# Head attention: the row maximum in two row groups, and weighted sums issued in pairs

### Which function is being tuned?

```python
q = (x @ W_q).reshape(Bn, Nn, NUM_HEADS, HEAD_DIM).transpose(0, 2, 1, 3)
...
scores = jnp.einsum('bhnd,bhmd->bhnm', q, k) / np.sqrt(HEAD_DIM).astype(np.float32)
adj = adjacency[None, None, :, :]
scores = jnp.where(adj == 0, -jnp.inf, scores)
attn = jax.nn.softmax(scores, axis=-1)
out = jnp.einsum('bhnm,bhmd->bhnd', attn, v)
```

### What does the change do?

High halves alone now give the maximum's scores: 32 rows for each head, head 0 of a pair in rows 0 to 31 and head 1 in rows 32 to 63 (for that head, the loads place the halves of k in another order). One unit is both heads of a row tile and 512 columns; it writes two banks and has 16 units a chunk instead of 32, one a step. The maximum's ring has two buffers of two banks, and the scores have two banks instead of three. The weighted sums of two steps are issued one behind the other, in odd steps.

```diff
--- before.py
+++ after.py
@@ -918,11 +918,11 @@
     BODY = 2 * STEPS
     CHUNKS = 2 * CH
     RT = T // CH
-    UNITS = 2 * RT * CH
+    UNITS = RT * CH
     TURN = UNITS // 4
     SLOTS = UNITS + 1
     PB, LAG = 4, 3
-    SB, MB = 3, 3
+    SB, MB = 2, 2
     mine = [g for g in range(BODY) if g % 4 == 1]
     with ExitStack() as stack:
         s = Scope(nc, stack, "a1")
@@ -936,7 +936,7 @@
         mshift = s.sb("mshift", [2 * RT, P], F16)
         oe = s.sb("oe", [2 * (HD * 2), 2, BANK])
         sc_ps = s.ps("sc_ps", [P, SB, BANK])
-        mx_ps = s.ps("mx_ps", [P, MB, BANK])
+        mx_ps = s.ps("mx_ps", [P, MB, 2, BANK])
         o_ps = s.ps("o_ps", [P, 2, BANK])
         mbias_early, mbias_loaded, units_ready = s.sem("mbias_early"), s.sem("mbias_loaded"), s.sem("units_ready")
         qk_loaded, v_loaded = [s.sem(f"qk_loaded{u}") for u in range(2)], [s.sem(f"v_loaded{u}") for u in range(2)]
@@ -951,7 +951,7 @@
 
             for a in range(2):
                 head = slice((2 * u + a) * HD, (2 * u + a + 1) * HD)
-                for row, m in ((0, "k_hi"), (1, "k_lo"), (2, "k_hi")):
+                for row, m in ((a, "k_hi"), (1 - a, "k_lo"), (2, "k_hi")):
                     sp.dma_start(ks[u][a][row * HD:(row + 1) * HD, :],
                                  io[m][bass.ds(b, 1), head, :].rearrange("one p n -> p (one n)")).then_inc(qk_loaded[u], 16)
                 for row, m in ((0, "q_hi"), (1, "q_hi"), (2, "q_lo")):
@@ -974,7 +974,11 @@
 
         def of_step(jt):
 
-            return [k for k, n in enumerate(slots(False)) if (TURN if n < 0 else n) // 2 == jt]
+            return [k for k, n in enumerate(slots(False)) if (TURN if n < 0 else n) == jt]
+
+        def ring(k, chunk_parity):
+
+            return (k + chunk_parity) % MB
 
         def place_shift(sp, chunk, u, c):
 
@@ -1037,18 +1041,20 @@
         def _(pe):
             def slot(k, chunk, u, c, first=False):
 
-                n = slots(first)[k]
+                n, buf = slots(first)[k], ring(k, c % 2)
                 if n < 0 and first:
                     return
                 if n < 0:
                     pe.wait_ge(rows_done, chunk)
                 pe.wait_ge(mx_taken, SLOTS * chunk + k + 1)
                 if n < 0:
-                    mm = nc.tensor.transpose(mx_ps[0:2 * RT, k % MB, 0:P], mrow[:], keep["ident"][:])
+                    mm = nc.tensor.transpose(mx_ps[0:2 * RT, buf, 0, 0:P], mrow[:], keep["ident"][:])
                 else:
-                    a, t, kc = n // (RT * CH), RT * c + n // CH % RT, n % CH
-                    mm = nc.tensor.matmul(mx_ps[:, k % MB, :], qs[u][a][0:K, t * P:(t + 1) * P], ks[u][a][0:K, kc * BANK:(kc + 1) * BANK],
-                                          start=True, stop=True)
+                    t, kc = RT * c + n // CH, n % CH
+                    for a in range(2):
+                        hi = slice(a * HD, (a + 1) * HD)
+                        mm = nc.tensor.matmul(mx_ps[:, buf, a, :], qs[u][a][hi, t * P:(t + 1) * P], ks[u][a][hi, kc * BANK:(kc + 1) * BANK],
+                                              start=True, stop=True)
                 mm.then_inc(mx_scored, 1)
 
             def weigh(g, i):
@@ -1092,25 +1098,27 @@
                         pe.wait_ge(qk_loaded[tu], LOADS * (i + on + 1))
                     mine_now = of_step(jt)
                     slot(mine_now[0], CHUNKS * i + g // T + 2, tu, tc)
-                    if g >= LAG:
-                        weigh(g - LAG, i)
+                    if g % 2 == 1:
+                        for due in (g - LAG, g - LAG + 1):
+                            if due >= 0:
+                                weigh(due, i)
                     for k in mine_now[1:]:
                         slot(k, CHUNKS * i + g // T + 2, tu, tc)
-                for g in range(BODY - LAG, BODY):
+                for g in range(BODY - LAG + 1, BODY):
                     weigh(g, i)
 
         @block.vector
         def _(dve):
             def slot(k, chunk, c, parity, masks, first=False):
 
-                n = slots(first)[k]
+                n, buf = slots(first)[k], ring(k, c % 2)
                 if n < 0 and first:
                     return
                 due = SLOTS * chunk + k + 1
                 if n < 0:
                     dve.wait_ge(mx_scored, due)
                     dve.wait_ge(shift_stored, 16 * (chunk - 1))
-                    nc.vector.tensor_scalar(mshift[:], mx_ps[0:2 * RT, k % MB, 0:P], -1.0 / SHIFT_UNIT, None,
+                    nc.vector.tensor_scalar(mshift[:], mx_ps[0:2 * RT, buf, 0, 0:P], -1.0 / SHIFT_UNIT, None,
                                             ALU.mult).then_inc(shift_ready, 1)
                     dve.wait_ge(shift_ready, chunk)
                     dve.sem_inc(mx_taken, 1)
@@ -1119,11 +1127,13 @@
                         dve.compute_val(due)
                     dve.wait_ge(*masks)
                     dve.wait_ge(mx_scored, due)
-                    t, kc = RT * c + n // CH % RT, n % CH
-                    nc.vector.tensor_tensor_reduce(out=mx_ps[:, k % MB, :], in0=mx_ps[:, k % MB, :],
-                                                   in1=mbias[:, t, kc * BANK:(kc + 1) * BANK], scale=1.0, scalar=-3.0e38,
-                                                   op0=ALU.add, op1=ALU.max,
-                                                   accum_out=mx[:, parity, n // CH, kc:kc + 1]).then_inc(mx_taken, 1)
+                    t, kc = RT * c + n // CH, n % CH
+                    for a in range(2):
+                        last = nc.vector.tensor_tensor_reduce(out=mx_ps[:, buf, a, :], in0=mx_ps[:, buf, a, :],
+                                                              in1=mbias[:, t, kc * BANK:(kc + 1) * BANK], scale=1.0, scalar=-3.0e38,
+                                                              op0=ALU.add, op1=ALU.max,
+                                                              accum_out=mx[:, parity, a * RT + n // CH, kc:kc + 1])
+                    last.then_inc(mx_taken, 1)
                 if k == SLOTS - 1:
                     dve.wait_ge(mx_taken, SLOTS * (chunk + 1) + MB)
                     nc.vector.tensor_reduce(mrow[:], mx[:, parity], AX.X, ALU.max).then_inc(rows_done, 1)
```

### What did one profiled run look like?

The page is one execution under the profiler, slowest core; times in us unless marked ns, Lnnn a source line. Parts: engine busy times, 40 slices in busy tenths (PEclk is TensorE's granted clock), DMA queues, the critical chain, the costliest instruction groups (busy, mean ns, idle before and its releaser), DMA issues. The chain is left out here.

```text
span 4131.3 us, 74321 instructions
## 1 busy us (share of the span) xinstructions
PE 3638.4 (88%) x20811; PEld 1931.0 (47%) x20811; DVE 3213.5 (78%) x7891; ACT 1723.0 (42%) x3431; POOL 1980.4 (48%) x868
## 2 busy tenths in 40 slices
PE   3227999876999999999999999999995889969999
PEld 2227999852222222222222222222223679869999
DVE  8996888766888888888888888887885745547777
ACT  5431111162555555555555555555552423320000
POOL 3430000010788888888888888887882201100000
PEclk6558999986999999999999999999997789989999
DMA  4321221156010000000000000001004534322211
GB/s 176 142 82 78 83 78 62 65 206 225 4 27 26 26 13 19 27 26 26 16 15 27 26 26 12 19 27 26 26 11 159 223 155 156 129 88 78 83 47 57
DMA packets 66876, 288.69 MB, mean 70 GB/s; under 512 B 12482, under 2 KB 14916, under 8 KB 47044
## 3 DMA queue, kind: packets, MB, share of 16 engines
q1 hardware_dynamic: 64228, 267.55, 18.5%
q0 software_dynamic: 2304, 16.84, 1.0%
HBM read 174.12 MB, written 110.23 MB: 69 GB/s over the span
## 5 line engine op out<-in xcount | busy, mean ns | idle before, releaser
L1186 POOL TENSOR_TENSOR a_w<-a_w,keep_mask_t 128x1024 f32<-128x1024 f32 x768 | 1723.9, 2269 | 430.2 <-ACT a_w L1173 430.2
L1123 DVE CUSTOM_DVE_ANT_0 a_mx_ps<-a_mx_ps,a_mbias 128x512 f32<-128x512 f32 x2112 | 1423.2, 709 | 345.2 <-PE a_mx_ps L1050 297.5
L1173 ACT ACTIVATE a_w<-a_sc_ps 128x512 f32<-128x512 f32 x2048 | 1112.3, 595 | 921.6 <-PE a_sc_ps L1087 920.0
L1066 PE MATMUL a_o_ps<-a_w,a_v 128*33 128x512 f32 x4096 | 1078.6, 606 | 2.9 <-POOL a_w L1186 2.9
L706 PE MATMUL g_acc<-g_hv,g_w 128*128 128x129 f32 x8192 | 924.4, 276 | 36.4 <-ACT g_hv L664 24.9
L706 PEld LDWEIGHTS g_acc<-g_hv,g_w 128*128 128x128 f32 x8192 | 922.9, 193 | 38.1 <-DVE g_w L643 38.1
L1050 PE MATMUL a_mx_ps<-a_ks,a_qs 96*128 96x512 f16 x2112 | 822.3, 397 | 31.8 <-DMA a_qs<-q_lo 18.5
L643 DVE SCALAR_TENSOR_TENSOR g_w<-g_row,keep_s,keep_mask_t 128x1024 f32<-128x1024 f32 x512 | 647.2, 1282 | 203.5 <-PE g_acc L706 184.4
L1050 PEld LDWEIGHTS a_mx_ps<-a_ks,a_qs 96*128 96x128 f16 x2112 | 200.2, 97 | 1027.8 <-DVE a_mx L1123 836.2
L1087 PE MATMUL a_sc_ps<-a_qs,a_ks 97*128 97x512 f16 x2048 | 624.3, 386 | 25.5 <-issue 25.5
L1066 PEld LDWEIGHTS a_o_ps<-a_w,a_v 128*33 128x33 f32 x4096 | 150.4, 109 | 438.1 <-issue 240.7
(11 more groups left out here) (157 smaller groups left out, 2445.3 us busy)
## 6 DMA issues: line engine op xcount, KB each, us to landing
p_x<-x SPq DMA_DIRECT2D x24, 1024.0 KB, 8.2
g_h<-h_nodes SPq DMA_DIRECT2D x16, 1032.0 KB, 6.1
p_adj_in<-in_adj SPq DMA_DIRECT2D x16, 1024.0 KB, 6.6
g_row<-u_rows SPq DMA_DIRECT2D x32, 512.0 KB, 7.9
a_v<-v SPq DMA_DIRECT2D x18, 528.0 KB, 3.6
a_ks<-k_hi SPq DMA_DIRECT2D x72, 128.0 KB, 2.8
a_qs<-q_hi SPq DMA_DIRECT2D x72, 128.0 KB, 3.1
v<-p_v SPq DMA_DIRECT2D x8, 1056.0 KB, 6.9
```

The costliest lines, as they stand in the source:

```text
L1066: mm = nc.tensor.matmul(o_ps[2 * HD * a:2 * HD * a + HD + 1, c % 2, :], v[u][:, jt, a, :], w[:, g % PB, a, :], start=(jt == 0), stop=(jt = ...
L1123: nc.vector.tensor_tensor_reduce(out=mx_ps[:, k % MB, :], in0=mx_ps[:, k % MB, :], in1=mbias[:, t, kc * BANK:(kc + 1) * BANK], scale=1.0, ...
L1173: nc.scalar.activation(w[:, g % PB, a], sc_ps[:, n % SB], ACT.Exp, scale=SCALE).then_inc(exp_done, 1)
L1186: nc.gpsimd.tensor_tensor(w[:, g % PB], w[:, g % PB], keep["mask_t"][:, jt, c * BANK:(c + 1) * BANK].unsqueeze(1).to_broadcast([P, 2, BANK ...
```

### What were the times without the change?

| | before |
|---|---|
| time, median of 3 runs | 4127.28 us (4122.46 to 4131.84) |
| the profiled execution's own time | 4133.08 us |
| its span | 4131.3 us |
| TensorE matmul busy | 3638.4 us (88%) |
| VectorE busy | 3213.5 us (78%) |
| GpSimd busy | 1980.4 us (48%) |
| ScalarE busy | 1723.0 us (42%) |
| score matmuls (L1087) | 2,048, started from 1038.5 to 3094.5 us |

### What did the forecast say?

TensorE's order of work was taken to bound head attention: 3.95 us a pair of steps plus 0.08 allowance gives 4.03 against 3.92. 512 pairs times 0.11 us adds 56 us: 4185 us, range 4115 to 4255.

### Faster or slower?

Change in run time: +1.8%.

The changed kernel took 4201.63 us (median of 4 runs, 4200.11 to 4203.62) against 4128.25 us of the kernel before (median of 4, 4122.46 to 4131.84): 73.4 us more, a ratio of 1.0179 (95% interval 1.0162 to 1.0197).

The account below looks back on a forecast made before the run.

Parts of the forecast that it names:

- TensorE sets the pace, by its order: Head attention, 1,024 steps of 1.96 us: TensorE's instructions follow each other without idle time, so it sets the pace.
- The wait and its length: Head attention, two score banks: odd step's scores wait for the even step's exponentials; a pair takes 4.03 us against 3.92.
- The allowance of 0.08 us: Estimate added to the 3.95 us pair for a weight load behind the wait and changing into row groups.
- The work saved: TensorE in head attention: maximum matmuls paired in row groups and sums issued together save some 0.5 us per two steps.
- GpSimd still fits, although a pair of sums needs a mask one step sooner: GpSimd's masks in head attention: 6.73 us needed of about 8.06 per four steps, despite the earlier need.
- The way to a faster kernel, odd scores that come off sooner and a pair of 3.8 us: Head attention: weights loaded ahead, exponentials starting earlier than 0.41 us behind their score; 4065 us; chance of faster 0.20.

### Why was the prediction right, and where a term was off?

The main cause: in the changed kernel the scores have two banks, and the even step has no weighted sum behind its scores, so TensorE reaches the odd step's scores before the exponentials that must empty those banks. It waits for them in every pair of steps, and a pair takes 4.05 us where two steps took 3.91, or 4.02 in the one pair of eight in which the maxima are turned. Over 448 such pairs and the 64 with a turn that is some 63 us of the 66 by which the stage grew; the whole kernel took 73.4 us more. Two comparisons show the cause. With the weighted sums put back into every step, and the row groups (the maximum matmuls of two heads side by side, on 32 rows each) and the two banks kept, the kernel took 4031.2 us, 170 us less than the changed one and 2.4% less than the kernel before. And in the kernel before with only the pairing added, three score banks gave 4073.82 us and two gave 4254.56.

The prediction step by step:

- *TensorE sets the pace, by its order.* Right: in the steady state it was busy all the time before, and after the change its order carries the wait.
- *The wait and its length.* The odd step's scores were to stand behind the even step's exponentials, and the pair was added up along that path. Right, and it carried the sum. Forecast 4.03 us a pair, measured 4.05: score to exponential 0.43 (forecast 0.41), two exponentials 1.09, release 0.04 (forecast 0.08), the second odd score 0.22, the change into row groups 0.11, maximum pair to sum 0.32 (forecast 0.31), two sums to the next score 1.84. The allowance of 0.08 us "for a weight load behind the wait and for changing into row groups" was nearly the right size for a partly wrong reason: all of it and a little more is the change into row groups, and the load costs nothing extra (load and matmul both start at 2038.23). That the sum came so close is in part luck: 0.04 us too much for the release and some 0.06 too little for the other terms nearly cancel.
- *The work saved.* Mis-sized. Row groups and pairing together were to save "some 0.5 us" of TensorE's work per two steps. The odd scores would stand at about 0.87 and 1.09 us of a pair without the wait (maximum pair at 0.54, 0.22 for it, 0.11 to change back, 0.22 for one score) and the second came off at 1.56: a wait of 0.47 us. A pair without it would be 4.05 less 0.47, 3.58 us, so the work saved is 0.33. This is an estimate worked out from the timeline; it leaves out what the masks would cost in so short a pair, and the change back from row groups to scores is taken as long as the change into them (with the sums put back into every step it took 0.10 us). What was missing are three changes between score and row groups in each pair, about 0.11 us each, against which stands one change into the sums that was saved and not counted (0.10): 0.44 for the maximum, 0.12 and 0.10 for the pairing, less 0.33, is 0.33. In the sum this made no difference, since work ahead of the wait is hidden by it.
- *GpSimd still fits, although a pair of sums needs a mask one step sooner.* Right: three masks take 6.30 us of the 8.10 of four steps, and of the idle time ahead of TensorE's weighted sums a GpSimd mask ended only 7 us ahead of the matmuls and 19 us ahead of their weight loads, in the whole kernel. The pair is long enough for it: with the pairing alone and three score banks, in pairs of about 3.7 us, a mask held the second sum for 0.13 us in every other pair.
- *The way to a faster kernel, odd scores that come off sooner and a pair of 3.8 us.* It did not come: the exponentials begin 0.43 us after their score, not earlier than the 0.41 assumed.

The total came at 4201.63 us against 4185 forecast (range 4115 to 4255): 73 us more than before instead of 56. A pair grew by 0.137 us instead of 0.11, which is 14 us more over 512 pairs; against it stand 7 us that the sum did not see, since the turn of the maxima, which cost 0.11 us in 64 pairs before, now lies under the wait. The rest was not followed up: some 3 us of the stage outside these pairs, 2 us of the span outside the stage, and 5 us by which the profiled execution of the kernel before lay above its median.

Two rules of the Trainium skill bear on this. The page TensorEngine Tiling (Array Packing), under Key Properties, says that a change of tiling mode drains TensorE; the trace is in line with it, with 0.11 us between a score matmul's 0.22 and the row-group pair behind it. The Trainium skill says on the same page, in Gotcha 1: PSUM Pressure, that row tiles write to different PSUM banks and so raise the pressure on them; here each unit of the maximum takes two banks and the third score bank was given up for it, and the runs price that bank at 180.7 us where sums are issued in pairs.

Not tried is the changed kernel with pairs, row groups and three score banks: its buffers would need nine banks (three for scores, four for maxima, two for sums), where both layouts here use eight.

### What carries over to other kernels?

An engine that works in program order hides another engine's latency behind whatever stands between two uses of one buffer. Before such work is grouped, lay out the starts of one new period and look at each buffer's next use: saved work ahead of a wait is worth nothing, and two changes that each save time (here 2.4% and 1.4%) can lose 1.8% together if one takes the buffers that the other needs. Where a change is made of parts, time the parts.

### What did the runs show that was not expected?

GpSimd's mask, the same instruction on the same data, took 2269 ns in the mean before and 2140 ns after. With pairs alone it was 2271 (three banks) and 2273 ns (two), so neither the pairing nor the wait makes it shorter; with the row groups and the sums apart it was 2217 ns, while VectorE's mask rose from 1221 to 1365 ns there. The traces show that it depends on how the two engines' masks fall together. In the kernel before, the 256 GpSimd masks that overlapped a VectorE mask by some 0.6 us took 2555 ns in the mean, the other 512 took 2126, and VectorE's masks were no shorter or longer for it. In the changed kernel the two overlap by 0.2 us or less in all but 9 cases, and a GpSimd mask takes some 2.13 us beside VectorE's or not. Which access is the cause was not measured.

The wait in every pair of steps, with TensorE busy for 7.50 of 8.00 us, left the granted clock at 1.00. At a batch's end TensorE stood for 3.49 us in the changed kernel, up to 2103.78, and the window of 8 us in which it starts again shows 0.50, that is 1.2 GHz:

```profile
2094.00:2102.00 8.00, 5.16 (x22) 1.05 (x22) 3.20 (x10) 3.13 (x6) 4.21 (x2) 0.98 0.61 166
2102.00:2110.00 8.00, 6.22 (x18) 1.36 (x20) 4.40 (x10) 4.32 (x8) 3.53 (x2) 0.50 0.44 123
2110.00:2118.00 8.00, 7.71 (x30) 1.64 (x26) 6.25 (x19) 3.05 (x7) 5.69 (x3) 0.88 0.00 1
```

The kernel before has the same dip (0.50 in a window of 8 us) after 3.56 us of idle time at its batch end, so the dip is common to both.
